# Strassen's scheme for the second product of the MLP too, with sums on GpSimd and slices of W1 loaded again in each group

### Which function is being tuned?

```python
x = x + 0.5 * ffn(layernorm(x))          # FFT, sparse product, inverse FFT: one 512x512 matrix M
u = layernorm(x)
v = u + s4d(layernorm(u) * n1w + n1b)    # s4d: a long convolution over time, and D times its input
g = layernorm(v) * n2w + n2b
g = gelu(g @ fc1_w.T + fc1_b, approximate=False)   # fc1: 512 -> 2048
g = g @ fc2_w.T + fc2_b                            # fc2: 2048 -> 512
x = x + v + g
x = x + 0.5 * ffn(layernorm(x))
```

### Which lines change?

fc2 becomes seven products as well. The weights W2 are split once, before the loop, into seven operands: three plain blocks and four sums. In each step `p` of fc1, GpSimd no longer makes the high half of h but four sums of its 128 x 256 blocks, each needing the one before; ScalarE makes the high halves of all seven operands, in four copies of 256, 512, 256 x 3 and 256 columns; VectorE makes the seven low halves in the same portions. The sums of step `p` become high halves in ScalarE's step `p + 2` and low halves in VectorE's step `p + 3`. fc2 then takes 7 x 48 matmuls of 256 columns per group, in two PSUM banks, and VectorE adds each result into x. Seven of the eight slices of h's new operands lie where W1 lies, so that seven eighths of W1 are loaded again in each group, one block after each product of fc2. W1 lies in slices by `p`, other buffers move, and the first product of fc2 is no longer begun among those of fc1.

```diff
+            def reload_w1(g, n):
+
+                i = RELOADS[n]
+                sp.wait_ge(fc2_psum, PROD * g + n + 1)
+                sp.dma_start(slices(0, HP - 1)[:, :, POS[i], :], w1_slices[:, POS[i], 0:HP - 1, :])\
+                  .then_inc(w2_raw[i], 16)
...
                     sp.wait_ge(product[S4], HP * g + HP)
                     sp.sem_inc(gate, 1)
-                    for half in range(2):
-                        turn_z2(g + 1, half)
+                    reload_w1(g, 0)
+                    reload_w1(g, 1)
+                    turn_z2(g + 1, 0)
+                    reload_w1(g, 2)
+                    reload_w1(g, 3)
+                    turn_z2(g + 1, 1)
+                    reload_w1(g, 4)
+                    reload_w1(g, 5)
+                    reload_w1(g, 6)
...
-            def hid_high(g, p, lower):
-
...
-                pool.tensor_scalar(hid[:, 0, p if lower else HP + p, :], h32[p % 3][:, 0 if lower else 1, :],
-                                   scale(S_H), None, ALU.mult).then_inc(h_high, 1)
+
+            def hid_sums(g, p):
+
+                n = HP * g + p
+                for ready in (h1_ready, h21_ready, h22_ready):
+                    pool.wait_ge(ready, n + 1)
+                if not (is_first(g) and p < 2):
+                    pool.wait_ge(sums_low, 2 * (n - 1))
+                a11, a21, a12, a22 = [h32(p, i) for i in range(4)]
+                pool.tensor_tensor(h_s3(p), a11, a21, ALU.subtract).then_inc(sums_done, 1)
+                pool.wait_ge(sums_done, 4 * (HP + n) + 1)
+                pool.tensor_tensor(a21, a21, a22, ALU.add).then_inc(sums_done, 1)
+                pool.wait_ge(sums_done, 4 * (HP + n) + 2)
+                pool.wait_ge(h_low, 2 * n + 1)
+                pool.tensor_tensor(a11, a21, a11, ALU.subtract).then_inc(sums_done, 1)
+                pool.wait_ge(sums_done, 4 * (HP + n) + 3)
+                pool.wait_ge(h_low, 2 * n + 2)
+                pool.tensor_tensor(a12, a12, a11, ALU.subtract).then_inc(sums_done, 1)
...
-                    hid_high(g, p, False)
-                    hid_high(g, p, True)
+                    hid_sums(g, p)
...
+            def hid_high(g, p):
+
+                if is_first(g) and p == 0:
+                    act.wait_ge(y_stored[7], 64)
+                act.wait_ge(h1_ready, HP * g + p + 1)
+                act.activation(hid(p)[:, X11, 0, :], h32(p, H_A11), ACT.Copy, scale=scale(S_H)).then_inc(h_high, 1)
...
+                else:
+                    act.activation(hid(p)[:, X12:X22 + 1, 0, :], h32(p, H_A12, 2).rearrange("p (n c) -> p n c", n=2),
+                                   ACT.Copy, scale=scale(S_H)).then_inc(h_high, 1)
+
+            def sum_high(g, p):
+
+                n = HP * g + p
+                act.wait_ge(sums_done, 4 * (HP + n) + 4)
+                act.activation(hid(p)[:, X2S:X4S + 1, 0, :], h32(p, H_A11, 3).rearrange("p (n c) -> p n c", n=3),
+                               ACT.Copy, scale=scale(S_H)).then_inc(sums_high, 1)
+                act.activation(hid(p)[:, X3S, 0, :], h_s3(p), ACT.Copy, scale=scale(S_H)).then_inc(sums_high, 1)
...
                     if s > 0:
                         act.wait_ge(c22_sum, n - 1)
-                        gelu(g, q, False, high, h32[q % 3][:, 1, high], h22_ready)
+                        gelu(q, h32(q, H_A22), h32(q, H_A22), False, h22_ready)
                         act.wait_ge(product[A22], n - 1)
-                        gelu(g, q, False, low, chain_a(q), h21_ready)
+                        gelu(q, h32(q, H_A12), chain_a(q), False, h21_ready)
                         act.wait_ge(c12_sum, n - 1)
-                        gelu(g, q, True, whole, h32[q % 3][:, 0, whole], h1_ready)
+                        gelu(q, h32(q, H_A11, 2), h32(q, H_A11, 2), True, h1_ready)
+                        hid_high(g, q)
+                    if s > 1:
+                        sum_high(g, s - 2)
+                sum_high(g, HP - 1)
                 if not is_last(g):
                     z2_all(g + 1)
             each_group(act, step)
...
+            X2_PARTS = ((0, 0), (0, 0), (0, 1), (1, 1), (1, 1), (0, 1), (1, 0))
+
+            def x2(g, n, par):
+
+                tokens, cols = X2_PARTS[n]
+                dve.wait_ge(fc2_psum, PROD * g + n + 1)
...
+                at = rbuf[par][:, tokens, :, cols * CB:(cols + 1) * CB]
+                dve.scalar_tensor_tensor(out=at, in0=fc2_bank(n).rearrange("p (j c) -> p j c", j=2), scalar=scale(C_2),
+                                         in1=at, op0=ALU.mult, op1=ALU.add).then_inc(x2_ready, 1)
...
-            def hid_low(g, p, lower):
-                hc = p if lower else HP + p
-                dve.wait_ge(h_high, HC * g + 2 * p + 1 + lower)
-                dve.scalar_tensor_tensor(out=hid[:, 1, hc, :], in0=h32[p % 3][:, 0 if lower else 1, :],
-                                         scalar=scale(S_H), in1=hid[:, 0, hc, :], op0=ALU.mult,
-                                         op1=ALU.subtract).then_inc(h_low, 1)
+            def low_of(p, a, b, src):
+
+                return dve.scalar_tensor_tensor(out=hid(p)[:, a:b, 1, :], in0=src.rearrange("p (n c) -> p n c", c=CB),
+                                                scalar=scale(S_H), in1=hid(p)[:, a:b, 0, :], op0=ALU.mult,
+                                                op1=ALU.subtract)
+
+            def hid_low(g, p):
+                n = HP * g + p
+                dve.wait_ge(h_high, 2 * n + 1)
+                low_of(p, X11, X11 + 1, h32(p, H_A11)).then_inc(h_low, 1)
+                dve.wait_ge(h_high, 2 * n + 2)
+                if p % 4 == 3:
+                    low_of(p, X12, X12 + 1, h32(p, H_A12))
+                    low_of(p, X22, X22 + 1, h32(p, H_A22)).then_inc(h_low, 1)
+                else:
+                    low_of(p, X12, X22 + 1, h32(p, H_A12, 2)).then_inc(h_low, 1)
+
+            def sum_low(g, p):
+                n = HP * g + p
+                dve.wait_ge(sums_high, 2 * n + 1)
+                low_of(p, X2S, X4S + 1, h32(p, H_A11, 3)).then_inc(sums_low, 1)
+                dve.wait_ge(sums_high, 2 * n + 2)
+                low_of(p, X3S, X3S + 1, h_s3(p)).then_inc(sums_low, 1)
...
                     if s > 0:
                         c22(g, s - 1)
                     if s > 1:
-                        hid_low(g, s - 2, False)
+                        hid_low(g, s - 2)
                     if s < HP:
                         c11(g, s)
                     if not is_first(g) and s < 4:
                         z3_whole(g - 1, s, 1 - par)
+                    if s > 2:
+                        sum_low(g, s - 3)
                     if s > 0:
                         c12(g, s - 1)
-                    if s > 1:
-                        hid_low(g, s - 2, True)
                     if not is_first(g) and 1 <= s < 5:
                         z3_split(g - 1, s - 1)
-                    if not is_first(g) and s == 5:
-                        for j in range(GT):
+                    if not is_first(g) and s in (5, 6):
+                        for j in range(2 * (s - 5), 2 * (s - 4)):
                             x3(g - 1, j, 1 - par)
...
-                hid_low(g, HP - 1, True)
+                hid_low(g, HP - 1)
+                sum_low(g, HP - 2)
                 if not is_last(g):
-                    for j in range(GT):
-                        mixed(g + 1, j, pair + par, 1 - par)
+                    mixed(g + 1, 0, pair + par, 1 - par)
+                    mixed(g + 1, 1, pair + par, 1 - par)
+                sum_low(g, HP - 1)
+                x2(g, 0, par)
+                if not is_last(g):
+                    mixed(g + 1, 2, pair + par, 1 - par)
+                    mixed(g + 1, 3, pair + par, 1 - par)
+                x2(g, 1, par)
+                if not is_last(g):
                     mixed_shift(g + 1)
                     for j in range(GT):
                         residual(g + 1, j, 1 - par)
-                x2(g, 0, par)
...
-            def fc2_part(g, j, pairs_of):
-                for p in pairs_of:
-                    for lower in range(2):
-                        hc = p if lower else HP + p
-                        if j == 0:
-                            pe.wait_ge(h_low, HC * g + 2 * p + 1 + lower)
-                        for n, (a, b) in enumerate(PASSES):
-                            last = pe.matmul(bank(4 + j % 2), hid[:, a, hc, j * P:(j + 1) * P], w2_sb[:, b, hc, :],
-                                             start=(p == 0 and not lower and n == 0),
-                                             stop=(p == HP - 1 and lower == 1 and n == 2), skip_group_check=True)
-                if p == HP - 1:
-                    last.then_inc(fc2_psum, 1)
-
-            pe.wait_ge(w1_loaded, 16 * 10)
+                part_product(g, S4, p, chain_c, False, True)
+
+            def fc2_product(g, n):
+                x, w = FC2[n]
+                if n > 1:
+                    pe.wait_ge(x2_ready, PROD * g + n - 1)
```

(93 more changed lines are left out.)

377 lines of the change are left out of this document (221 added, 156 removed).

### What does the profiler show before the change?

How to read it: one execution, slowest core, us unless ns; L and a number is a source line. 1 busy time by engine, 2 the same in 40 slices (tenths; PEclk the granted TensorE clock), 3 DMA queues, 4 the chain that set the end, 5 groups by cost and what they waited for, 6 DMA issues and landing times.

```text
span 2025.0 us, 34587 instructions
## 1 busy us (share of the span) xinstructions
PE 1889.9 (93%) x12395; PEld 1188.5 (59%) x12416; DVE 1378.3 (68%) x2394; ACT 917.4 (45%) x1523; POOL 971.3 (48%) x678
## 2 busy tenths in 40 slices
PE   7887888599849999999999999999999999999999
PEld 6443344376636657575665757566575756657574
DVE  3789999778967565666666566666656666665663
ACT  3577778665644434243343424334342533424250
POOL 0687778555336435253543425354343635434361
PEclk9999999799979999999999999999999999999999
DMA  7153337379991432323142232314233232323221
GB/s 260 63 188 125 125 109 261 100 213 288 282 284 42 79 80 75 66 64 70 53 79 74 70 78 63 70 53 79 67 75 80 63 64 58 79 61 75 65 43 42
DMA packets 283004, 210.63 MB, mean 104 GB/s; under 512 B 193106, under 2 KB 227538, under 8 KB 281043
## 3 DMA queue, kind: packets, MB, share of 16 engines
q1 hardware_dynamic: 282836, 208.35, 38.0%
HBM read 103.97 MB, written 66.56 MB: 84 GB/s over the span
## 4 chain that ended last, share of the span: by engine, by line
PE 77%; DVE 10%; issue 4%; ACT 3%; DMA 2%; POOL 2%; SPq 1%; DVEq 0%; ACTq 0%; POOLq 0%
PE psum L1974 33%; PE psum L1930 29%; PE psum L1837 9%; PE psum L1888 2%; DVE bn L1248 2%; PE psum L1800 1%; PE psum L1879 1%; DVE arena L1405 1%; DVE ring L1455 1%; PE psum L1897 1%; DVE va L1241 1%; POOL arena L693 1%; DMA taps<-taps_copies 1%; DVE bn L1413 1%; ACT ring L967 1%
## 5 line engine op out<-in xcount | busy, mean ns | idle before, releaser
L1974 PE MATMUL psum<-arena 128*128 128x512 f16 x3072 | 668.3, 379 | 0.0
L1930 PE MATMUL psum<-arena 128*128 128x256 f16 x5376 | 598.1, 273 | 29.1 <-DMA arena<-taps 23.4
L1930 PEld LDWEIGHTS psum<-arena 128*128 128x128 f16 x5376 | 524.9, 98 | 105.6 <-issue 31.2
L1974 PEld LDWEIGHTS psum<-arena 128*128 128x128 f16 x3072 | 300.6, 98 | 355.6
L1837 PE MATMUL psum<-m_parts,taps 128*128 128x512 f16 x1536 | 359.0, 390 | 47.2 <-DVE taps L1377 44.2
L826 POOL TENSOR_SCALAR arena<-ring,sc 128x512 f16<-128x512 f32 x192 | 298.4, 1566 | 136.2 <-ACT ring L1091 131.1
L1837 PEld LDWEIGHTS psum<-m_parts,taps 128*128 128x128 f16 x1536 | 151.2, 100 | 228.0 <-issue 68.1
L673 POOL TENSOR_TENSOR va<-va,mhalf 128x4 f32<-128x4 f32 x47 | 48.2, 1026 | 468.7 <-DVE va L1241 468.3
L1105 ACT ACTIVATE ring<-psum 128x256 f32<-128x256 f32 x96 | 36.9, 384 | 358.3 <-PE psum L1930 347.7
L826 POOL TENSOR_SCALAR arena<-spare,sc 128x512 f16<-128x512 f32 x64 | 99.4, 1565 | 182.3 <-ACT spare L1091 180.4
L1675 DVE SCALAR_TENSOR_TENSOR arena<-ring,sc,arena 128x512 f16<-128x512 f32 x192 | 178.5, 930 | 11.8 <-POOL arena L826 11.8
(11 more groups left out here) (202 smaller groups left out, 2440.1 us busy)
## 6 DMA issues: line engine op xcount, KB each, us to landing
arena<-in_x SPq DMA_DIRECT2D x16, 1024.0 KB, 7.5
x_scratch<-arena SPq DMA_DIRECT2D x16, 1024.0 KB, 5.3
taps<-taps_copies SPq DMA_DIRECT2D x64, 256.0 KB, 4.2
y_scratch<-arena SPq DMA_DIRECT2D x32, 512.0 KB, 6.1
arena<-y_scratch SPq DMA_DIRECT2D x15, 1024.0 KB, 6.1
arena<-x_scratch SPq DMA_DIRECT2D x15, 1024.0 KB, 5.5
out<-arena SPq DMA_DIRECT2D x15, 1024.0 KB, 4.3
taps<-taps_copies SPq DMA_DIRECT2D x64, 128.0 KB, 4.5
```

What stands on the lines that cost most here:

```text
L1930: last = pe.matmul(chain(p), w1_sb[i][:, a, k, p * P:(p + 1) * P], gt[:, 4 * i + 2 * b + k, :], start=start and n == 0, stop=stop and n == ...
L1974: last = pe.matmul(bank(4 + j % 2), hid[:, a, hc, j * P:(j + 1) * P], w2_sb[:, b, hc, :], start=(p == 0 and not lower and n == 0), stop=(p ...
```

### How long did it take before?

| | |
|---|---|
| time, median of 3 runs (lowest to highest) | 2026.84 us (2026.71 to 2030.03) |
| the profiled execution: its own time, its span | 2026.81 us, 2025.0 us |
| TensorE matmuls busy | 1889.9 us (93%) |
| VectorE busy | 1378.3 us (68%) |
| GpSimd busy | 971.3 us (48%) |
| ScalarE busy | 917.4 us (45%) |
| chain that ended last: TensorE, VectorE, ScalarE | 77%, 10%, 3% of the span |
| matmuls of fc2 (L1974), of fc1 (L1930) | 668.3 us for 3072, 598.1 us for 5376 |

### What did the forecast say?

ScalarE's and VectorE's waits on each other in fc1 were taken to bound the kernel: fc1 62 us plus fc2 39 us, about 101 us a group, 12.4 us more, 200 us in sixteen; 2230 us, range 2130 to 2330.

### What happened to the run time?

Run time went up by 24.4%.

| | before | after |
|---|---|---|
| time, median (lowest to highest) | 2026.92 us (2026.71 to 2030.03) | 2522.1 us (2513.09 to 2531.48) |
| ratio to before, 95% interval | 1 | 1.2439 (1.2392 to 1.2486) |
| TensorE matmuls busy, span | 1889.9 of 2025.0 us | 1989.8 of 2521.5 us |
| VectorE, ScalarE, GpSimd busy | 1378.3, 917.4, 971.3 us | 1615.8, 1217.9, 1084.6 us |
| TensorE's granted clock, mean | 0.976 | 0.917 |

The kernel became 495 us slower, where 203 us were forecast. No engine is full: VectorE, the busiest beside TensorE, works 64% of the span. TensorE is idle for 2521.5 - 1989.8 = 531.7 us, where it was idle for 135.1 us, and its matmuls, which have fewer columns, are busy 99.9 us longer.

A forecast was written before the change was run, and what follows sets the result against it.

The forecast's parts named there:

- fc2: Second product of each group: 37.0 us of matmuls in place of 41.6 us, 39 us with its own waits.
- the ring: In fc1, ScalarE's and VectorE's waits on each other: 3.6 us a step before, about 8.4 us after, which TensorE must follow.
- hand-overs: Passing work between engines in fc1's loop of waits: 0.5 us, an estimate, within the step of about 8.4 us.
- the second FFN hides in the ring: In fc1, about 62 us after; 47 us before with the second FFN among it; no separate time added for the second FFN.
- fc1's 62 us of ring steps: First three steps about 14 us together, six full ones 50 us; with C22 early in the last, about 62 us.
- the reloads of W1 cost little: Loading W1 again in each group: little cost beside the ScalarE-VectorE waits in fc1; no size given.
- GpSimd's chain of four sums fits in the ring: In each step of fc1, GpSimd's four sums fit in the step set by ScalarE and VectorE; no size given.

### Why was the prediction right in its direction and wrong in its size?

The forecast was 2230 us, 10% slower, because the work that prepares h for fc2 lengthens a ring of waits between ScalarE and VectorE. It became 2522.1 us, 24% slower. A group takes 120.5 us; 101 us were forecast, and it was 88.6 us. Of the 19.5 us that the forecast missed, 12.3 us lie in fc1 (74.3 us against 62), 4.5 us in fc2 (43.5 us against 39) and 2.8 us in a wait at the group's head, which it had at nothing.

**The main cause** is the place in the engines' lists of the added work on ScalarE and VectorE inside fc1, and that TensorE's second FFN adds its time to theirs. In the seven-product scheme every step of fc1 needs ScalarE's copies from PSUM and VectorE's sums in turn, which closes a ring of waits from one sum of the block C12 to the next. The change puts four copies of ScalarE and three more low halves of VectorE into that ring, and the interval went from 4.59 us, TensorE's own time for a step, to 7.7 to 9.4 us, and to 13.6 us where the second FFN stands in it. With the same instructions in another order on the two engines the kernel took 2395.05 us; with only the second FFN's products moved to where TensorE waits it took 2379.29 us; with both, 2294.52 us. So 228 of the 495 us were lost to order alone, since no instruction was removed.

- **Right: the ring.** It was sized at 8.4 us a step; full steps without the second FFN take 7.7 to 8.0 us, and one takes 9.4 us, where VectorE and GpSimd also form the second FFN's input. In part this is luck: in the step of 7.94 us ScalarE's four added copies take 2.6 us (2.3 us forecast) and VectorE's four low halves 3.2 us (2.7 us), while nothing of the 0.5 us given to hand-overs was needed, since an instruction in these rows often starts about 0.1 us before the one ahead of it on its engine has ended.
- **Wrong: that the second FFN hides in the ring.** The forecast made up fc1's 62 us of ring steps alone and put the second FFN's products, 10.5 us of TensorE in the kernel before, at nothing, without a reason. The ring waits for TensorE too: after the second FFN's products, TensorE still has to make the two products whose results ScalarE copies first. VectorE stands idle for 7.6 and 8.3 us meanwhile, and the two steps with the second FFN take 13.6 and 13.7 us, 11.7 us more than two steps of 7.8 us. That is nearly all of the 12.3 us by which fc1 was missed. Moved into TensorE's waits, the same products gave 143 us back. This is the step that failed most.
- **Wrong: that the reloads of W1 cost little.** Without them the kernel took 2433.75 us, 88 us less. TensorE's waits for W1 and for the transposed input at the head of each group, up to 4.6 and 3.6 us, both went; one of 2.4 to 4.1 us in every second group, with no releaser in the profile, showed in their place, and TensorE's matmuls became faster by 2.9 us a group. The reloads had been weighed against the ring, but their waits stand at the head of a group, when the ring has hardly begun.
- **Too small: fc2.** 39 us were forecast for 37.0 us of matmuls; it takes 43.5 us, 40.0 us of matmuls at a granted clock of 0.94 and 3.5 us of waits. From the third on, each product may start only after VectorE's sum of the one before the last, since the seven share two PSUM banks, and VectorE has the next group's input in its list between them. These waits (47.8 us in the whole execution) were read in the trace and not tested apart.
- **Left out: the clock.** TensorE's busy time in a group went up to 97.57 us, where 88.56 - 4.6 = 84.0 us were to be expected, so that of the 36.6 us between 84.0 and 120.5 us 23.0 are waits and 13.6 slower matmuls. The granted clock in the group is 0.90, where it was 1.00; one matmul of fc1 takes 710.3/5376 = 0.132 us on average, where it took 0.111 us. The Trainium skill's page "TensorE: Matmul & The Clock Gate" (section "HAM oscillation — how this bites in real kernels") describes a kernel in which waits for DMAs between groups of matmuls bring the array to its lower clock again and again. The trace agrees, here mostly with waits for other engines: the clock is lower where there are waits, and with the waits removed step by step it rose from 0.90 to 0.94, 0.96 and 0.98 in a group (the two engines' lists reordered; the second FFN's products moved as well; the reloads left out as well), with TensorE busy 92.48, 89.67 and 87.65 us. What the clock costs by itself was not tried; where the ring sets the pace, a slower matmul may cost nothing.
- **Right, but not free: GpSimd's chain of four sums fits in the ring.** With three of them left out only 65 us came back, and the trace shows where: VectorE's low halves are faster without GpSimd beside them, by 0.60 us in a step of 7.94 us. The forecast had sized the low halves as they are without GpSimd: about 0.47 us for the last of them, which takes 0.94 us.

Not every microsecond has an owner. Order and reloads together make 316 of the 495 us; of the 180 us that remain, the waits of fc2, the gap at the end of fc1, the wait at the head of every second group and the slower matmuls are visible in the trace but were not isolated.

### What carries over to other kernels?

When a full TensorE is relieved by giving the other engines more work, follow one step around every loop of waits between in-order engines: what counts is what stands in an engine's list between the wait it is released by and the instruction the next engine waits for, not its busy share, which was 64% at most for the engines beside TensorE here. Moving the added copies and low halves out of that stretch, with no work removed, gave 127 us back. Work that TensorE does itself was hidden in this ring only where it stood at a place at which TensorE waits: the same products gave 143 us by a change of place.

### What did the runs show of the hardware that had not been expected?

- One and the same low half on VectorE (scalar_tensor_tensor, 256 columns, both inputs in SBUF) takes 0.48 us with GpSimd idle (in the kernel with three of GpSimd's sums left out) and 0.94 us while GpSimd runs a sum in SBUF; beside a longer one of GpSimd (1.98 us) it took 1.48 us. VectorE's sum of C12, with one input in PSUM, took 0.41 us at 1569.33 while a sum of GpSimd ran, as it does without one. The Trainium skill's page "SBUF — State Buffer" (section "SBUF: two separate sides") says that VectorE and GpSimd share one pair of ports as an exclusive lock, also against VectorE's instructions with two SBUF inputs, so that the loser waits for the whole instruction of the other. The rows agree: GpSimd's sum began at 1612.55 and took 1.24 us, so it ended at 1613.79, and the low half that began beside it at 1613.13 ended at 1614.07, about 0.3 us after it. Here the added sums on GpSimd lengthened the low halves that the change also added.

```profile
1612.55 1.24 POOL L942 TENSOR_TENSOR ring<-ring 128x256 f32<-128x256 f32 x1 [0.16 <-POOL ring L939]
1613.13 0.94 DVE L1844 SCALAR_TENSOR_TENSOR arena<-consts,sc,arena 128x256 f16<-128x256 f32 x1
```

- In TensorE's timeline after, 48 matmuls of 256 columns took 7.08 us after a wait of 2.8 us and 5.49 us after one of 2.1 us in the next group. The length of that wait alone does not decide it: the same 48 took 5.49 us after 2.50 us with the second FFN's products moved, and 7.08 us after 1.95 us with the two engines' lists reordered as well.
